# Turned scores for two more blocks, and narrow products on constants at the start, in a gated cross-attention and feed-forward kernel

## The chip, the cores and the metric

The kernel runs on one core of a Trainium2 chip. The metric is the device time of one execution in microseconds (us); lower is better. The core's engines work side by side and meet only at semaphores: TensorE (PE, matrix products, with its weight loads listed apart as PEld), VectorE (DVE), ScalarE (ACT), GpSimd (POOL), and SyncE (SP), which issues the DMAs.

## The reference, cut to what matters

x has 4 x 1024 rows of 256, the context 4 x 64 rows of 256, W is 256 x 256, and the feed-forward part has 768 hidden columns with integer weights.

```
ex = layernorm(x) @ W.T + b
eother = ctx @ W.T + b
align = softmax(einsum('bld,bmd->blm', ex, eother))
x = x + tanh(g_xattn) * einsum('blm,bmd->bld', align, ctx)
n = layernorm(x)
gate = n @ wg.T ; up = n @ wu.T          # wg, wu, wd = integers / 127
x = x + tanh(g_ffn) * ((silu(gate) * up) @ wd.T)
```

## The kernel before, in words

The 4096 rows are 32 tiles of 128, in nine blocks of 2, 2, 4, 4, 4, 4, 4, 4, 4 tiles (blocks 0 to 8). The kernel is written by hand: each engine has one list of instructions in a fixed order, with semaphore waits between them. It is a pipeline over blocks. In step k of the main loop TensorE does, in this order: gate and up products of block k for hidden chunks 0 and 1 (`gate_up(k, 0)`, `gate_up(k, 1)`, L1023), the scores of block k+3, for blocks up to 3 the transposes of the probabilities of block k+2, `gate_up(k, 2)`, the products of probabilities and context of block k+2 (`attend`, L985), `gate_up(k, 3)` to `gate_up(k, 5)`, and the down products of block k (`down`, L1037). In steps 1 and 2 the block k+2 (3 and 4) is attended, and the block k+3 (4 and 5) is scored. A chunk's products may start when ScalarE has read the gate bank of two chunks earlier (`silu`, L374) and VectorE the up bank (`h_of`, L748).

Scores exist in two forms:

- Plain (`score`, L929): for each tile the 128 columns of x are the stationary operand and 64 columns of keys the moving one, in two products of float32, each done as two in the trace. A block of four tiles makes 16 products in the trace; the result has rows on the partitions, as VectorE needs it.
- Turned (`score_turned`, L942, blocks 6, 7 and 8): the keys (64 columns) are the stationary operand, and two tiles of x at a time the moving one, 256 columns; two such products sit side by side in the two halves of the array. The result is transposed, so VectorE copies it to SBUF (`copy_scores_T`, L657), and TensorE turns it back by two transposes (`turn_back`, L949).

After the scores, `row_max` (L639, L647, L650) on VectorE, the exponentials on ScalarE (L327) and the split of the probabilities on VectorE prepare the attention of the next step. The small arithmetic of the two layer norms is done on GpSimd (`pool_factors`, L520 to L553). For blocks 2 and 3 (`SHARED_NORM`) the second normalisation of the four tiles is shared: ScalarE does tiles 0 and 1 (`normalise`, L355), VectorE tiles 2 and 3 (`normalise_last`, L726). ScalarE makes the high half of each activation of the hidden layer (L380), and GpSimd the low half (`h_low`, L506).

Scores of blocks 3 and later are written to the bank `out_ps[1]`, which is also where the down products of tiles 2 and 3 of a block go. Blocks 0 and 1 have two tiles and use `out_ps[0]` alone.

At the start TensorE has little to do and waits for data. There it makes products on constants (`keep_warm`, L1065): 7 before the first data, 1 later, 2 after the scores of blocks 0 and 1, and 3 after the transposes of block 0's probabilities. Each has a stationary operand of 128 x 128 and 512 moving columns of float16, and nobody reads the result.

Of the kernel before, what the change touches and what calls it, by code (L numbers as in the profile page):

```python
# [7 lines left out]
F16 = mybir.dt.float16  # L8
# [6 lines left out]
P = 128  # L15
# [18 lines left out]

SPREAD = (6, 7)

TURNED_FROM = 6

SHARED_NORM = (2, 3)

def gated_cross_attention_and_ffn(nc, x, x_T, ctx_T_in, ctx_m_in, W_laid, w_gate, w_up, w_down,
                                  w_gate_low, w_up_low, w_down_low, shape, out):
    B, S, D, M, HID = shape
    DC = D // P
    HC = HID // P
    NB = len(BLOCK_TILES)
    FIRST = [sum(BLOCK_TILES[:k]) for k in range(NB + 1)]
# [6 lines left out]
    with ExitStack() as stack:  # L55
# [6 lines left out]
        def sem(name):  # L62
            return stack.enter_context(nc.semaphore(name))
# [84 lines left out]
        warm = sb("warm", [P, BLOCK // 2], F32)  # L148
# [8 lines left out]
        up_ps = [psum("up_ps0"), psum("up_ps1")]  # L157
        out_ps = [psum("out_ps0"), psum("out_ps1")]
        att_ps = [psum("att_ps0"), psum("att_ps1")]
# [18 lines left out]
        gate_free, up_free, out_free = sem("gate_free"), sem("up_free"), sem("out_free")  # L178
# [406 lines left out]
        def _(dve):  # L585
# [66 lines left out]
            def copy_scores_T(a):  # L652
                dve.wait_ge(sT_done, a - TURNED_FROM + 1)

                if a > TURNED_FROM:
                    dve.wait_ge(s_done, a)
                v.tensor_copy(scores_T[:], out_ps[1][:, 0:BLOCK // 2]).then_inc(sT_copied, 1)  # L657
# [87 lines left out]
            def h_of(k, c):  # L745
                n = BLOCK_TILES[k] * P
                dve.wait_ge(gate_free, 6 * k + c + 1)
                v.scalar_tensor_tensor(out=h32[:, c, 0:n], in0=up_ps[c % 2][:, 0:n], scalar=H_SCALE / (LN_SCALE * QUANT),  # L748
                                       in1=silu[:, c % 2, 0:n], op0=ALU.mult, op1=ALU.mult).then_inc(up_free, 1)
# [90 lines left out]
            for k in range(1, NB):  # L840
                next1, next2, next3, next4 = k + 1 < NB, k + 2 < NB, k + 3 < NB, k + 4 < NB
                pairs = BLOCK_TILES[k + 2] // 2 if next2 else 0
                add_ffn(k - 1)
                if next2:
                    attention_factor(k + 2)
                late = k + 2 >= PROBS_MOVED_FROM
                h_of(k, 0)
                h_of(k, 1)
                if k + 1 in SHARED_NORM:
                    normalise_last(k + 1)  # L850
                if TURNED_FROM <= k + 3 < NB:
                    copy_scores_T(k + 3)
                if k == LAST:
                    find_wide_weights()
                h_of(k, 2)
                if pairs:
                    add_attention(k + 2, 0)
                if pairs and k > 1:
                    add_attention(k + 2, 1)
                h_of(k, 3)  # L860
                if pairs and k == 1:
                    add_attention(k + 2, 1)
                if late and next3:
                    row_max(k + 3, out_ps[1])
                elif pairs:
                    norm_stats2(k + 2, 0)
                    if late:
                        norm_stats2(k + 2, 1)
                h_of(k, 4)
                if pairs and not late:  # L870
                    norm_stats2(k + 2, 1)
                if next1 and k + 1 >= MOVED_FROM:
                    x_low(k + 1)
                h_of(k, 5)
                if late and next3:
                    norm_stats2(k + 2, 0)
                    norm_stats2(k + 2, 1)
                if next3 and not late:
                    row_max(k + 3, out_ps[1])
                if k + 1 < MOVED_FROM:  # L880
                    x_low(k + 1)
                if next4:
                    norm_stats1(k + 4, tiles=(0, 1))
                if not next1:
                    dve.wait_ge(wide_sum, 1)
                    v.tensor_copy(wide_flag[:], att_ps[0][0:1, 0:1]).then_inc(flag_set, 1)
                if next4:
                    norm_stats1(k + 4, tiles=(2, 3))
                elif k < LAST:
                    largest_weight(k - LAST + 3)  # L890
                if next3:
                    split_probs(k + 3)
# [26 lines left out]
        def _(pe):  # L919
            mm = nc.tensor.matmul  # L920
# [13 lines left out]
            def score_turned(a):  # L934
                pe.wait_ge(xT_in[a], 16)

                pe.wait_ge(out_free, FIRST[a - 3])
                x_of = xT[:, FIRST[a] * D:FIRST[a + 1] * D].rearrange("p (t g c i) -> p t g c i", g=2, c=DC, i=P)
                b = batch_of(a, 0)
                for c in range(DC):  # L940
                    for g in range(2):
                        last = mm(out_ps[1][g * M:(g + 1) * M, 0:BLOCK // 2].rearrange("p (t i) -> p t i", i=P),  # L942
                                  key_T[:, c, b * M:(b + 1) * M], x_of[:, :, g, c], start=(c == 0), stop=(c == DC - 1))
                last.then_inc(sT_done, 1)

            def turn_back(a):
                pe.wait_ge(sT_copied, a - TURNED_FROM + 1)
                for t in range(MAX_TILES // 2):
                    last = nc.tensor.transpose(out_ps[1][:, BLOCK // 2 + t * P:BLOCK // 2 + (t + 1) * P], scores_T[:, t * P:(t + 1) * P], ident[:])  # L949
                last.then_inc(s_done, 1)  # L950
# [112 lines left out]
            def keep_warm(n, bank):  # L1063
                for _ in range(n):
                    mm(bank[:], warm[:].bitcast(F16)[:, 0:P], warm[:].bitcast(F16), start=True, stop=True)  # L1065

            pe.wait_ge(warm_set, 1)
            keep_warm(7, att_ps[1])
            pe.wait_ge(W_in, 16)
            gram_half(0, 0, hi=D + 1)  # L1070
            pe.wait_ge(w_mean_set, 1)
# [20 lines left out]
            pe.wait_ge(key_copied, 1)  # L1092
            score(0)
            score(1, gate_ps[0])
            keep_warm(2, up_ps[0])
            pe.wait_ge(ident_set, 2)
            transpose_probs(0)
            keep_warm(3, up_ps[0])
            pe.wait_ge(ctxm_in[0], 16)

            pe.wait_ge(s_added, 1)
# [38 lines left out]
            for k in range(1, NB):  # L1140
                next1, next2, next3 = k + 1 < NB, k + 2 < NB, k + 3 < NB
                late = k + 2 >= PROBS_MOVED_FROM
                gate_up(k, 0)
                gate_up(k, 1)
                if next3:

                    pe.wait_ge(s_added, k + 3)
                    if k + 3 >= TURNED_FROM:
                        score_turned(k + 3)
                    else:  # L1150
                        score(k + 3, out_ps[1])
                if next2 and not late:
                    transpose_probs(k + 2)
                gate_up(k, 2)
                if TURNED_FROM <= k + 3 < NB:
                    turn_back(k + 3)
                if next2:

                    if 0 < k < 6:
                        pe.wait_ge(ctx_split, batch_of(k + 2, 0) + 1)  # L1160
                    attend(k + 2)
                gate_up(k, 3)
                if k in SPREAD:
                    down(k, 0)
                gate_up(k, 4)
                if not next1:
                    pe.wait_ge(wide_col, 1)
                    mm(att_ps[0][0:1, 0:1], w_wide[:], ones_col[:], start=True, stop=True).then_inc(wide_sum, 1)
                gate_up(k, 5)
                if next1:  # L1170
                    if k + 1 < MOVED_FROM:
                        pe.wait_ge(x1_ready, FIRST[k + 3] // 2)
                        t2(k + 1)
                    if k == 2 and k + 3 < TURNED_FROM:
                        for c in range(4):
                            down(k, c, (0, 1))

                        pe.wait_ge(s_added, k + 4)
                        for c in range(4):
                            down(k, c, (2, 3))  # L1180
                        down(k, 4)
                        down(k, 5)
                    else:

                        if next3 and late:
                            pe.wait_ge(s_added, k + 4)
                        for c in range(1 if k in SPREAD else 0, HC):
                            down(k, c)
                else:

                    pe.wait_ge(gate_free, 6 * k + 5)
                    for c in range(HC - 2):
                        down(k, c)
                    for j in range(BLOCK_TILES[k]):
                        for c in range(HC - 2, HC):
                            down(k, c, (j,))

            with pe.If(weights_are_wide(pe)):
                pe.wait_ge(out_free, TILES)
                pe.wait_ge(wf_ready, 3)  # L1200
                with pe.Fori(0, TILES) as t:
# [12 lines left out]
                    for c in range(HC):  # L1214
                        last = mm(out_ps[0][:, 0:D], h32[:].rearrange("p c n -> p (c n)")[:, c * P:(c + 1) * P], wdF_T[:, c],
                                  start=(c == 0), stop=(c == HC - 1))
# [58 lines left out]
```

## Time and profile before

| what | value |
|---|---|
| median of 3 runs | 175.28 us (174.32 to 175.54) |
| profiled execution, its own time | 174.86 us |
| span of the profiled execution | 173.1 us |
| mean granted TensorE clock | 0.996 |
| busy: PE, PEld, DVE, ACT, POOL | 163.8, 107.7, 119.1, 117.5, 94.5 us |

The span reaches from the first to the last instruction; the execution's time is 1.76 us longer. "Busy" is the sum of the times in which an engine had an instruction at work; matmuls are pipelined, so a busy TensorE can still have short waits in it, which show only as a step between two starts that is longer than the usual one.

### The profile page before, as it was taken

Reading aid. Unit: us, or ns where it says so; the run is one execution under the profiler, and the core shown is the slowest. Engines: PE = TensorE matmul, PEld = TensorE weight load, DVE = VectorE, ACT = ScalarE, POOL = GpSimd, SP = SyncE. Lnnn points to the kernel's source line nnn. Section 1 sums busy time; section 2 is a strip of 40 time slices with the busy share of each in tenths; the row PEclk is TensorE's granted clock in tenths of the full one; section 3 lists DMA queues with packets and bytes.
Section 4 is the critical chain, followed back from the end, with each engine's and each line's share of the span. In section 5 each row is a group of like instructions: output and inputs, shape, how many; then the busy total and the mean of one; then the engine's idle time right before and its main releaser. Section 6 shows DMA issues by size and latency. Waiting matters only on the chain.

```text
span 173.1 us, 3231 instructions
## 1 busy us (share of the span) xinstructions
PE 163.8 (95%) x1071; PEld 107.7 (62%) x1071; DVE 119.1 (69%) x315; ACT 117.5 (68%) x252; POOL 94.5 (55%) x217
## 2 busy tenths in 40 slices
PE   7999897999999999999999999999999999999980
PEld 3868686777665484548564865476557545753660
DVE  2859979767976997589738983898499534853440
ACT  3454996985986776977697788678876178426510
POOL 2100538864369577556784767278546865606620
PEclk9999999999999999999999999999999999999998
DMA  5999999940020082106120523042404320620012
GB/s 173 348 310 300 408 409 408 423 158 0 0 71 24 0 123 82 69 4 121 31 120 4 110 43 127 0 82 46 146 4 79 73 90 4 121 121 0 0 31 94
DMA packets 21344, 20.59 MB, mean 119 GB/s; under 512 B 16080, under 2 KB 17360, under 8 KB 21328
## 3 DMA queue, kind: packets, MB, share of 16 engines
q1 hardware_dynamic: 21328, 20.39, 37.7%
q8 instruction: 9, 0.15, 0.4%
q14 instruction: 7, 0.06, 0.1%
HBM read 12.39 MB, written 4.19 MB: 96 GB/s over the span
## 4 chain that ended last, share of the span: by engine, by line
PE 67%; ACT 14%; DVE 9%; POOL 5%; issue 3%; DVEq 0%; POOLq 0%
PE gate_ps L1023 19%; PE up_ps L1023 18%; PE out_ps L1037 16%; DVE h L748 3%; PE att_ps L985 3%; ACT hhi L380 3%; POOL hlo L506 3%; ACT silu L374 2%; PE att_ps L1065 2%; PE out_ps L942 2%; ACT probs L327 2%; DVE y_sb L760 1%; DVE row_lo L735 1%; PE gate_ps L1045 1%; ACT row_hi L364 1%
## 5 line engine op out<-in xcount | busy, mean ns | idle before, releaser
L506 POOL TENSOR_TENSOR hlo<-h,hhi 128x512 f16<-128x512 f32 (+1 forms) x54 | 59.8, 1112 | 42.6 <-ACT hhi L380 42.5
L748 DVE SCALAR_TENSOR_TENSOR h<-up_ps,silu 128x512 f32<-128x512 f32 (+1 forms) x54 | 34.0, 629 | 31.3 <-ACT silu L374 31.0
L380 ACT CAST hhi<-h 128x512 f16<-128x512 f32 (+1 forms) x54 | 30.7, 568 | 22.6 <-DVE h L748 22.6
L1037 PE MATMUL out_ps<-wd_T,hhi 128*128 128x256 f16 x180 | 40.6, 273 | 1.3 <-POOL hlo L506 1.3
L1037 PE MATMUL out_ps<-wd_T,hlo 128*128 128x256 f16 x180 | 40.5, 273 | 0.0
L374 ACT ACTIVATE silu<-gate_ps 128x512 f32<-128x512 f32 (+1 forms) x54 | 29.4, 546 | 14.4 <-PE up_ps L1023 14.4
L1023 PE MATMUL gate_ps<-xhi,wg_T 128*128 128x512 f16 (+1 forms) x108 | 29.6, 356 | 1.1 <-ACT xhi L369 0.5
L1023 PE MATMUL up_ps<-xlo,wu_T 128*128 128x512 f16 (+1 forms) x108 | 29.6, 355 | 0.0
L1023 PE MATMUL gate_ps<-xlo,wg_T 128*128 128x512 f16 (+1 forms) x108 | 29.6, 355 | 0.0
L1023 PE MATMUL up_ps<-xhi,wu_T 128*128 128x512 f16 (+1 forms) x108 | 29.5, 355 | 0.0
L1037 PEld LDWEIGHTS out_ps<-wd_T,hhi 128*128 128x128 f16 x180 | 17.6, 98 | 6.2 <-POOL hlo L506 3.0
L1037 PEld LDWEIGHTS out_ps<-wd_T,hlo 128*128 128x128 f16 x180 | 17.6, 98 | 2.9
L1023 PEld LDWEIGHTS up_ps<-xlo,wu_T 128*128 128x128 f16 x108 | 10.6, 98 | 10.2
L1023 PEld LDWEIGHTS gate_ps<-xlo,wg_T 128*128 128x128 f16 x108 | 10.6, 98 | 10.2
L1023 PEld LDWEIGHTS up_ps<-xhi,wu_T 128*128 128x128 f16 x108 | 10.5, 97 | 10.2
L355 ACT ACTIVATE xn<-xs,shift,rsqrt 128x256 f32<-128x256 f32 x26 | 15.4, 596 | 0.6 <-POOL shift L553 0.6
L760 DVE SCALAR_TENSOR_TENSOR y_sb<-out_ps,out_coef,xs 128x256 f32<-128x256 f32 x30 | 12.4, 471 | 4.4 <-PE out_ps L1037 4.4
L1023 PEld LDWEIGHTS gate_ps<-xhi,wg_T 128*128 128x128 f16 x108 | 9.0, 98 | 10.3 <-issue 5.2
L327 ACT ACTIVATE probs<-scores,neg_max 128x64 f32<-128x64 f32 x32 | 10.8, 339 | 1.6 <-DVE neg_max L647 1.5
L704 DVE SCALAR_TENSOR_TENSOR xs<-att_ps,attn_coef,xs 128x256 f32<-128x256 f32 x28 | 11.6, 475 | 0.0
L720 DVE BATCH_NORM_STATS2 stats<-xs 128x6 f32<-128x256 f32 x32 | 11.4, 412 | 0.0
L593 DVE BATCH_NORM_STATS2 stats<-xs 128x6 f32<-128x256 f32 x32 | 11.4, 411 | 0.0
(151 smaller groups left out, 222.3 us busy)
## 6 DMA issues: line engine op xcount, KB each, us to landing
xs<-in_x SPq DMA_DIRECT2D x7, 512.0 KB, 11.1
xT<-in_x_T SPq DMA_DIRECT2D x7, 512.0 KB, 11.8
out_y<-y_sb SPq DMA_DIRECT2D x6, 512.0 KB, 2.6
wg_int<-in_w_gate SPq DMA_DIRECT2D x1, 768.0 KB, 17.4
wu_int<-in_w_up SPq DMA_DIRECT2D x1, 768.0 KB, 18.1
wd_int<-in_w_down SPq DMA_DIRECT2D x1, 768.0 KB, 18.9
xs<-in_x SPq DMA_DIRECT2D x2, 256.0 KB, 3.2
xT<-in_x_T SPq DMA_DIRECT2D x2, 256.0 KB, 4.4
```

Source lines behind the costliest of these rows:

```text
L327: last = nc.scalar.activation(probs[:, h, j], scores[:, h, j], ACT.Exp, bias=neg_max[:, h, j:j + 1], accum_out=prob_sum[:, h, j:j + 1])
L355: nc.scalar.activation(xn2[:, j], x_tile(FIRST[a] + j), ACT.Identity, bias=shift[:, 1, j:j + 1], scale=rsqrt[:, 1, j:j + 1]).then_inc(xn2_ ...
L374: nc.scalar.activation(silu[:, c % 2, 0:n], gate_ps[c % 2][:, 0:n], ACT.Silu, scale=1.0 / (LN_SCALE * QUANT)).then_inc(gate_free, 1)
L380: nc.scalar.copy(hhi[:, c, 0:n], h32[:, c, 0:n]).then_inc(hhi_ready, 1)
L506: nc.gpsimd.tensor_tensor(hlo[:, c, 0:n], h32[:, c, 0:n], hhi[:, c, 0:n], ALU.subtract).then_inc(hlo_ready, 1)
L593: v.bn_stats(stats[:, half, at + j], x_tile(FIRST[k] + j)).then_inc(bn1_done, 1)
L704: last = v.scalar_tensor_tensor(out=x_tile(FIRST[a] + j), in0=banks[j if a == 0 else pair][:, (0 if a == 0 else j % 2 * D):(D if a == 0 el ...
L720: last = v.bn_stats(stats[:, 1, j], x_tile(FIRST[a] + j))
L748: v.scalar_tensor_tensor(out=h32[:, c, 0:n], in0=up_ps[c % 2][:, 0:n], scalar=H_SCALE / (LN_SCALE * QUANT), in1=silu[:, c % 2, 0:n], op0=A ...
L760: v.scalar_tensor_tensor(out=y_sb[:, k % 2, j * D:(j + 1) * D], in0=y_bank(k, j)[:, y_cols(k, j)], scalar=out_coef[:, 0:1], in1=x_tile(FIR ...
L1023: last = mm(bank[:, 0:w].rearrange("p (j t) -> p j t", t=P), w_T[:, d, c * P:(c + 1) * P], half[:, k % 2, 0:BLOCK_TILES[k], d], start=(n = ...
L1037: last = mm(y_bank(k, j)[:, y_cols(k, j)], half[:, c, j * P:(j + 1) * P], wd_T[:, c], start=(c == 0 and n == 0 and first), stop=(c == HC - ...
```

## The change

It does three things.

1. `TURNED_FROM` goes from 6 to 4, so that the scores of blocks 4 and 5 (steps 1 and 2 of the loop) take the turned form as well. Their `score_turned` doesn't wait for `out_free`. In steps 1 and 2, whose next block is in `SHARED_NORM`, the transposes back come after `gate_up(k, 3)` and not after `gate_up(k, 2)`. With `TURNED_FROM` at 4, step 2 also leaves the special order of its down products (tiles 0 and 1 of chunks 0 to 3 first, then a wait for the scores of block 5 to be read, then tiles 2 and 3) and takes the common one: first the wait, then chunk after chunk with all four tiles.
2. VectorE's `copy_scores_T(k + 3)` stands ahead of `normalise_last(k + 1)`. For steps 1 and 2 it is a new instruction in that place; from step 3 on there is no `normalise_last`, so nothing moves there.
3. The 7, 2 and 3 products on constants become 28, 8 and 12 products of 128 columns each, with a stationary operand of 128 x 64, written to 64 partitions. The single one between them stays as it is.

```diff
-TURNED_FROM = 6
+TURNED_FROM = 4
...
                 h_of(k, 0)
                 h_of(k, 1)
+                if TURNED_FROM <= k + 3 < NB:
+                    copy_scores_T(k + 3)
                 if k + 1 in SHARED_NORM:
                     normalise_last(k + 1)
-                if TURNED_FROM <= k + 3 < NB:
-                    copy_scores_T(k + 3)
...
             def score_turned(a):
                 pe.wait_ge(xT_in[a], 16)
-                pe.wait_ge(out_free, FIRST[a - 3])
+                if a > 5:
+                    pe.wait_ge(out_free, FIRST[a - 3])
...
+            def keep_warm_narrow(n, bank, width):
+                for _ in range(n):
+                    for at in range(0, 512, width):
+                        mm(bank[0:M, at:at + width], warm[:].bitcast(F16)[:, 0:M], warm[:].bitcast(F16)[:, at:at + width], start=True, stop=True)
+
             pe.wait_ge(warm_set, 1)
-            keep_warm(7, att_ps[1])
+            keep_warm_narrow(7, att_ps[1], P)
...
             score(1, gate_ps[0])
-            keep_warm(2, up_ps[0])
+            keep_warm_narrow(2, up_ps[0], P)
             pe.wait_ge(ident_set, 2)
             transpose_probs(0)
-            keep_warm(3, up_ps[0])
+            keep_warm_narrow(3, up_ps[0], P)
...
                 gate_up(k, 2)
-                if TURNED_FROM <= k + 3 < NB:
+                if TURNED_FROM <= k + 3 < NB and k + 1 not in SHARED_NORM:
                     turn_back(k + 3)
                 if next2:
...
                     attend(k + 2)
                 gate_up(k, 3)
+                if TURNED_FROM <= k + 3 < NB and k + 1 in SHARED_NORM:
+                    turn_back(k + 3)
                 if k in SPREAD:
                     down(k, 0)
```

## Rows read from the trace of the kernel before

**Rows 1.** The page's chain of work that ended last, shares by engine.

```profile
PE 67%; ACT 14%; DVE 9%; POOL 5%; issue 3%; DVEq 0%; POOLq 0%
```

**Rows 2.** Busy time by stretch: length, then each engine, clock, DMA share, GB/s.

```profile
33.00:46.70 13.70, 12.92 (x112) 10.93 (x111) 10.16 (x31) 11.09 (x28) 7.57 (x24) 1.00 0.25 99
46.70:58.20 11.50, 11.50 (x66) 6.67 (x65) 8.98 (x23) 8.40 (x21) 8.22 (x23) 1.00 0.12 36
```

**Rows 3.** Timeline of PE, step 1: start, us, what, count [idle before <- releaser].

```profile
37.47 0.38 PE L1023 MATMUL gate_ps<-xhi,wg_T 128*128 128x256 f16 x2
...
40.69 0.38 PE L1023 MATMUL gate_ps<-xhi,wg_T 128*128 128x256 f16 x2
...
41.87 0.38 PE L1023 MATMUL gate_ps<-xhi,wg_T 128*128 128x256 f16 x2
...
46.28 0.28 PE L1037 MATMUL out_ps<-wd_T,hhi 128*128 128x256 f16 x1 [0.32 <-POOL hlo L506]
```

**Rows 4.** Timeline of PE, step 2.

```profile
50.18 1.89 PE L929 MATMUL out_ps<-key_T,xT 128*128 128x64 f32 x16
51.91 0.59 PE L1023 MATMUL gate_ps<-xhi,wg_T 128*128 128x512 f16 x2
...
57.62 0.59 PE L1023 MATMUL up_ps<-xlo,wu_T 128*128 128x512 f16 x2
58.21 0.59 PE L1023 MATMUL gate_ps<-xhi,wg_T 128*128 128x512 f16 x2
```

**Rows 5.** Timeline of PE, step 3, whose scores are turned.

```profile
68.72 1.08 PE L942 MATMUL out_ps<-xT,key_T 128*64 128x256 f32 x8
69.73 0.61 PE L1023 MATMUL gate_ps<-xhi,wg_T 128*128 128x512 f16 x2
...
71.47 0.38 PE L949 MATMUL out_ps<-ident,scores_T 128*128 128x128 f32 x2
```

**Rows 6.** Timeline of DVE, steps 1 and 2.

```profile
40.12 0.42 DVE L748 SCALAR_TENSOR_TENSOR h<-up_ps,silu 128x256 f32<-128x256 f32 x1 [0.97 <-ACT silu L374]
...
41.30 0.42 DVE L748 SCALAR_TENSOR_TENSOR h<-up_ps,silu 128x256 f32<-128x256 f32 x1
...
52.04 0.69 DVE L748 SCALAR_TENSOR_TENSOR h<-up_ps,silu 128x512 f32<-128x512 f32 x1 [1.18 <-ACT silu L374]
53.08 1.28 DVE L726 TENSOR_SCALAR xn<-xs,rsqrt,shift 128x256 f32<-128x256 f32 x2 [0.35 <-POOL shift L553]
55.21 0.69 DVE L748 SCALAR_TENSOR_TENSOR h<-up_ps,silu 128x512 f32<-128x512 f32 x1 [0.84 <-ACT silu L374]
...
57.38 0.68 DVE L748 SCALAR_TENSOR_TENSOR h<-up_ps,silu 128x512 f32<-128x512 f32 x1
```

**Rows 7.** Groups by form, DVE's copy of turned scores: busy, mean ns.

```profile
L657 DVE COPY scores_T<-out_ps 128x256 f32<-128x256 f32 x3 | 1.2, 414 | 0.0
```

**Rows 8.** Timeline of ACT, step 2, the probabilities of block 4.

```profile
51.90 0.61 ACT L339 CAST probs_T<-probs_T 128x512 fp32r<-128x512 f16 x1
```

**Rows 9.** Timeline of PE, the start.

```profile
1.17 3.17 PE L1065 MATMUL att_ps<-warm 128*128 128x512 f16 x7 [1.17 <-DVE warm L776]
4.13 2.27 PE L1045 MATMUL gate_ps<-W_rows 128*128 128x257 f32 x10
...
10.51 0.59 PE L1065 MATMUL up_ps<-warm 128*128 128x512 f16 x2
11.20 0.54 PE L959 MATMUL att_ps<-ident,probs 128*64 128x128 f32 x2
11.58 0.81 PE L1065 MATMUL up_ps<-warm 128*128 128x512 f16 x3
12.39 0.67 PE L976 MATMUL att_ps<-ctx_m,probs_F 64*128 64x256 f32 x2
...
13.42 0.41 PE L959 MATMUL att_ps<-ident,probs 128*64 128x128 f32 x2
13.66 1.47 PE L1052 MATMUL up_ps<-ctx_T,gram 128*128 128x192 f32 x8
```

## Prediction, made before the changed kernel was run

> **What bounds the kernel now.** I read the page's chain of waits first [rows 1]: TensorE holds 67% of it, so a shorter TensorE list looks like time won. But the share is a mean over stages, so next I read busy time by stretch around the two steps that change [rows 2]. From 33.0 to 46.7 (step 1) TensorE was busy 12.92 of 13.70 us, from 46.7 to 58.2 (most of step 2) 11.50 of 11.50. Last I read the timelines of single engines there, since busy time hides short waits.
>
> Step 1 is not TensorE's. It is a block of two tiles: a chunk of gate and up products has eight products of 256 columns, four pairs of 0.22 us, 0.87 us in all. Chunk 4 starts at 40.69 and is through at 41.56, yet chunk 5 starts at 41.87 [rows 3]: 0.31 us late. The only thing it can wait for is h of chunk 3 on VectorE, 41.30 to 41.72 [rows 6]. The step's last down products then wait for GpSimd until 46.28 [rows 3]. So in step 1 ScalarE, VectorE and GpSimd set the pace, TensorE follows.
>
> Step 2 looks full. But at 57.62 a pair of products starts, a pair of 512 columns takes 0.43 us (the step from one row to the next elsewhere in this stage), and chunk 5 starts at 58.21 and not at 58.05 [rows 4]. VectorE's h of chunk 3 ran 57.38 to 58.06 [rows 6]. So TensorE catches up with the VectorE chain exactly there: 0.16 us of waiting, in an engine that the view calls 100% busy. What TensorE saves in step 2 ahead of 58.21 is to be counted against that meeting point.
>
> **The change part by part.** The sum is made against the profiled execution, 174.86 us (span 173.1 and 1.76 around it), which lies 0.42 below the median of the runs, 175.28; I add the difference to the median.
>
> *Turned scores on TensorE.* Plain scores of a block take 51.91 - 50.18 = 1.73 us [rows 4]. Turned ones take 69.73 - 68.72 = 1.01 us, and the two transposes back about 0.2 (0.38 for two whose tails overlap what follows, as the tails do everywhere) [rows 5]. TensorE saves 1.73 - 1.01 - 0.2 = about 0.5 us in each of two steps, less the joints (say 0.1 each, an estimate): 0.4 us each, 0.8 in all, if TensorE were the bound in both.
>
> *Step 1, what becomes of it.* The scores of block 4 end some 0.7 us earlier, but the next chunk 2 starts at 37.47 [rows 3] behind ScalarE's and VectorE's first chunk of the step, and these don't depend on scores of block 4. The transposes back fall between chunks 3 and 4: they push chunk 4 from 40.69 to 40.8 or 40.9, and chunk 5 has 0.31 us of slack in front. Gain 0; loss 0 as long as the pair costs under 0.3 + 0.1. The scores are read by VectorE only at the end of the step, so turning back is never late.
>
> *Step 2, what becomes of it.* Chunk 2 can start at 51.2 in place of 51.91; its h of chunk 0 (before 52.04 in the list, long through) doesn't hold it. Attention of block 4 needs ScalarE's copy, over at 52.51 [rows 8]; TensorE gets there at about 52.7, so it stays free of a wait, by 0.2 us. Chunk 3 ends at 55.6, transposes back to 55.8, then chunk 4 needs h of chunk 2, which VectorE makes from 55.21 to 55.90 behind a wait for ScalarE [rows 6]; that ScalarE work hangs on GpSimd's shift (the normalisation at 53.08 waited for it [rows 6]), not on TensorE. So chunk 4 starts at 56.0 and ends at 57.75, and chunk 5 still waits for h of chunk 3 at 58.06, hence 58.21 again. The saved 0.4 us becomes a wait of nearly 0.5. Gain 0, at best the 0.05 to 0.1 by which VectorE's adds of the attention might run a bit sooner; they follow h of chunk 2 in VectorE's list, so I count nothing.
>
> From 58.21 on TensorE has no such gaps until past 120, so what isn't won by 58.21 isn't won.
>
> *The copy on VectorE.* Two more copies of 0.41 us [rows 7]. In step 1 the copy goes between h of chunk 1 and the normalisation; VectorE then idles 0.97 us before h of chunk 2 at 40.12 [rows 6], so it is hidden with 0.6 to spare. In step 2 h of chunk 1 starts at 52.04 and runs 0.69, and the normalisation starts at 53.08 after 0.35 us of idling for GpSimd's shift. The copy takes 0.41 with the usual overlap of 0.08 at the joint, so it ends when the shift comes: hidden, with no reserve. If it is 0.1 late, the normalisation (1.28 us, to 54.4) still has 0.84 us of idle time behind it [rows 6]. The copy being ahead of the normalisation means that only VectorE's own two tiles wait for it. Cost 0. What is queued behind the copy's wait for the turned products is h of chunk 2; those products end at 51.3 and so never hold it.
>
> *The dropped wait and the down order in step 2.* The scores of block 5 are read by VectorE right after h of chunk 3, so from about 58.0 to 58.9; the down products start at 59.9. Waiting for them first costs nothing, and by the common order chunk 3's low half is needed 1.3 us later than before. 0. If reading came after 59.9, each tenth would be a tenth at the end.
>
> *Narrow products at the start.* The columns are the same: 28 x 128 = 7 x 512. The seven wide ones ran from 1.17 to 4.13, 0.42 us each, at half the speed of later ones (0.22 us each: 0.81 for three against 0.59 for two) [rows 9]; the lower of the two clock levels (1.2 GHz) before, the upper (2.4) after. The clock came up during the first W products, after the seven. The first W products follow at 4.13 with no idle time, so the seven are on the path. Behind the two at 10.51 there are 0.26 us until the transposes at 11.20 (10.51 + 0.43 = 10.94), behind the three at 11.58 there are 0.16 us until 12.39. What a product with 64 stationary and 128 moving columns in float16 takes in a row is not in the trace. From below: a quarter of a wide one, 0.054 us at the upper level and 0.106 at the lower; then nothing changes. From above: the products of L959 have the same shape in float32, and two of them take 13.66 - 13.42 = 0.24 us, 0.12 each [rows 9]. By 0.12: 28 x 0.014 = +0.4, then 8 x 0.12 = 0.96 against 0.43, less the 0.26 of slack, +0.27, then 12 x 0.12 = 1.44 against 0.65, less 0.16, +0.63: together +1.3 us. But float32 moves columns at half pace (192 columns every 0.16 us at L1052 [rows 9], so 128 in 0.11), and only 0.01 of the 0.12 is left over. So I take about 0.06 us: 8 cost 0.05 more and 12 cost 0.07 more, both within the slack. 0, with +1.3 as the upper end.
>
> One rule speaks against it. The Trainium skill, "TensorE: Matmul & The Clock Gate", section "Back-to-back issue gap", gives about 81 ns per product for a sustained stream of load and product at 128 columns; no row here shows such a stream. An estimate by that page: 8 take 0.65 (inside the slack), 12 take 0.97 against 0.65, less 0.16 of slack, so the sum would be +0.2 and not 0.
>
> Sum: 0 (turned) + 0 (copy) + 0 (order) + 0 (narrow) = 174.86 for an execution like the profiled one, 175.3 as a median.
>
> **The rivals.** *A, TensorE's saving arrives.* If the meeting at 58.21 is softer than it looks (VectorE's chain moves forward with the attention products, or part of step 1 does wait on TensorE), the end moves by up to 0.4 + 0.4 = 0.8: 174.5. For it: the chain of waits calls TensorE the holder of step 2 from 46.28 on. Against it: the 0.16 us before 58.21, and the waits of step 1.
>
 It decides if the lower level lasts beyond 4.4; against it speaks that the columns moved and the gaps are unchanged. The same mechanism could take the clock down again around 10 to 13, where the other 20 are. This is the slower side.
>
> *C, narrow products are slow in a row.* The price above, between 0.12 a piece and the slack: +0.2 to +1.3, 175.5 to 176.6. It decides from 0.085 us a piece (8) and 0.07 (12), where the slack is used up. All that follows on the path (attention of block 0, keys of the other batches, the weight casts) comes later by it.
>
> *D, the change doesn't do what it says:* the copy on VectorE, with no reserve in step 2, comes late and pushes h of chunk 2 and all after it. By the 0.84 us of idle time behind the normalisation this needs more than 0.8 us of delay; I give it nothing of its own.
>
> **How the numbers follow.** Forecast (nothing moves, 174.9 to 175.6) 0.5; A 0.17; C 0.2; B 0.13. The likeliest time is 175.3. The range from 174.0 to 176.9 holds the forecast, A with the lower edge of what the runs of before spread over (174.32), and C with its upper end; it leaves B out. About 1% (1.75 us) is what a measurement of this kernel can tell from no change. Faster than 173.5 nothing above gives; 0.05 for what I don't see. Slower than 177.0: B, 0.12 (and a rest of C). Within 1%: 0.83.
>
> **What would show it in the changed profile.** Chunk 5 of step 2 starting at about 58.2 behind VectorE's h of chunk 3, with a TensorE step of about 0.45 us too much in front: the forecast. A start at 57.8 or before: A. W products at a step of more than 0.22 us past 4.5: B. The distance from one narrow product to the next, and whether the transposes at 11.20 and the attention at 12.39 start later: C. TensorE's scores in steps 1 and 2 at 1.0 us, and VectorE idle before its normalisation in step 2 gone: the turned part as sized. The prediction is wrong if the path from 33 to 58 turns out to lead through the scores, or if the start shifts by more than 0.3 us.

## The result

| | median | runs |
|---|---|---|
| before | 175.08 us | 19, 174.32 to 176.37 |
| changed | 173.95 us | 19, 173.20 to 174.75 |

The ratio is 0.9926 (95% interval 0.9906 to 0.9945): faster by 0.74%, some 1.3 us (the two medians differ by 1.13), where no change was forecast. The profiled execution took 173.20 us with a span of 171.4, against 174.86 and 173.1. It is the fastest of the 19 changed ones, so the 1.7 us between the two profiles are more than the change is worth on average.

**Up to the last addition nothing was won.** The timeline of PE of the changed kernel, step 1, then step 2 (columns as in [rows 3]):

```profile
35.09 1.08 PE L943 MATMUL out_ps<-xT,key_T 128*64 128x256 f32 x8
36.11 0.66 PE L968 MATMUL att_ps<-ident,probs_hl 128*128 128x128 f32 x4
37.49 0.38 PE L1024 MATMUL gate_ps<-xhi,wg_T 128*128 128x256 f16 x2 [0.72 <-DVE h L748]
...
40.57 0.38 PE L950 MATMUL out_ps<-ident,scores_T 128*128 128x128 f32 x2
40.79 0.38 PE L1024 MATMUL gate_ps<-xhi,wg_T 128*128 128x256 f16 x2
...
41.89 0.38 PE L1024 MATMUL gate_ps<-xhi,wg_T 128*128 128x256 f16 x2
...
46.30 0.28 PE L1038 MATMUL out_ps<-wd_T,hhi 128*128 128x256 f16 x1 [0.32 <-POOL hlo L506]
...
50.30 1.08 PE L943 MATMUL out_ps<-xT,key_T 128*64 128x256 f32 x8
51.31 0.60 PE L1024 MATMUL gate_ps<-xhi,wg_T 128*128 128x512 f16 x2
...
55.71 0.38 PE L950 MATMUL out_ps<-ident,scores_T 128*128 128x128 f32 x2
56.05 0.59 PE L1024 MATMUL gate_ps<-xhi,wg_T 128*128 128x512 f16 x2
...
57.34 0.59 PE L1024 MATMUL up_ps<-xlo,wu_T 128*128 128x512 f16 x2
58.21 0.59 PE L1024 MATMUL gate_ps<-xhi,wg_T 128*128 128x512 f16 x2 [0.28 <-DVE h L748]
```

The scores take 1.0 us, and each stage that they free ends at the time it had before: 37.49, 41.89, 46.30 and 58.21 against 37.47, 41.87, 46.28 and 58.21 [rows 3, 4]. The saving stands as waits, with their releaser named. VectorE's copy lies where it was put, and the normalisation behind it doesn't move (53.08 in [rows 6]):

```profile
52.67 0.41 DVE L657 COPY scores_T<-out_ps 128x256 f32<-128x256 f32 x1
53.09 1.28 DVE L726 TENSOR_SCALAR xn<-xs,rsqrt,shift 128x256 f32<-128x256 f32 x2
```

The start, PE of the changed kernel, answering to [rows 9]: the narrow products run at 0.106 and, later, 0.056 us each, and what follows starts within 0.04 us of before.

```profile
1.17 3.04 PE L1071 MATMUL att_ps<-warm 128*64 128x128 f16 x28 [1.17 <-DVE warm L776]
4.14 2.23 PE L1046 MATMUL gate_ps<-W_rows 128*128 128x257 f32 x10
...
10.57 0.63 PE L1071 MATMUL up_ps<-warm 128*64 128x128 f16 x8
11.17 0.54 PE L960 MATMUL att_ps<-ident,probs 128*64 128x128 f32 x2
11.64 0.86 PE L1071 MATMUL up_ps<-warm 128*64 128x128 f16 x12
12.43 0.70 PE L977 MATMUL att_ps<-ctx_m,probs_F 64*128 64x256 f32 x2
```

**The gain lies behind the last addition.** VectorE's last addition and SyncE's four last stores, first before, then changed (SPq rows are the time SyncE spends issuing):

```profile
168.19 0.48 DVE L760 SCALAR_TENSOR_TENSOR y_sb<-gate_ps,out_coef,xs 128x256 f32<-128x256 f32 x1
167.48 3.40 SPq L277 DMA_DIRECT2D out_y<-y_sb  x4
168.33 2.07 SPq L277 DMA_DIRECT2D out_y<-y_sb  x1
```

```profile
168.15 0.48 DVE L760 SCALAR_TENSOR_TENSOR y_sb<-gate_ps,out_coef,xs 128x256 f32<-128x256 f32 x1
167.43 1.80 SPq L277 DMA_DIRECT2D out_y<-y_sb  x4
168.28 0.45 SPq L277 DMA_DIRECT2D out_y<-y_sb  x1
```

The last addition is 0.04 us earlier, the four stores are issued in 1.80 and not 3.40 us: 1.6 of the 1.7 us of span. It is all in the third store, 2.07 us against 0.45; below, a store is called held when its issue takes that much longer. Busy time by stretch shows the hole in the DMAs (last two columns: DMA share, GB/s), before and changed:

```profile
169.00:169.50 0.50, 0.00 (x0) 0.00 (x0) 0.00 (x0) 0.00 (x0) 0.00 (x0) 1.00 0.37 125
169.50:170.00 0.50, 0.00 (x0) 0.00 (x0) 0.00 (x0) 0.00 (x0) 0.00 (x0) 1.00 0.00 0
```

```profile
169.00:169.50 0.50, 0.00 (x0) 0.00 (x0) 0.00 (x0) 0.00 (x0) 0.00 (x0) 1.00 0.79 264
169.50:170.00 0.50, 0.00 (x0) 0.00 (x0) 0.00 (x0) 0.00 (x0) 0.00 (x0) 1.00 0.79 264
```

The DMA list has one more thing there. Before, 168.25 to 172.0, beside the stores' packets:

```profile
q1 hardware_dynamic: 576, 0.52, 41.8%
q8 instruction: 1, 0.02, 2.6%
```

It is one transfer of 16 KB of instructions, which starts at 168.48 and takes 1.55 us. It ends at 170.03, and the held store's issue ends 0.37 us later. In the changed kernel the like transfer starts at 164.2, when no store is under way. The changed kernel has 24 more products and 24 more weight loads on TensorE (1095 against 1071 each), 48 records: 36 pairs from the narrow products, less 12 pairs from the turned scores. That made theory F: the length of TensorE's list decides when this transfer falls, and the transfer holds the store. Its rivals were T (turned scores give the gain) and N (half-width products give it, through the clock).

### The profile page after: what moved, and what is told of

Its sections match the earlier page's. It is cut to its first block, busy times and chain, and to the rows that moved or that the text cites. A ratio compares the mean times of both kernels' runs of the same rounds, so it can differ in the third digit from the quotient of the medians.

```text
span 171.4 us, 3282 instructions
## 1 busy us (share of the span) xinstructions
PE 163.2 (95%) x1095; PEld 107.9 (63%) x1095; DVE 119.7 (70%) x317; ACT 117.4 (68%) x252; POOL 94.3 (55%) x217
## 4 chain that ended last, share of the span: by engine, by line
PE 61%; ACT 15%; DVE 12%; POOL 6%; issue 4%; DVEq 0%
PE gate_ps L1024 16%; PE out_ps L1038 16%; PE up_ps L1024 16%; DVE h L748 4%; ACT hhi L380 3%; ACT silu L374 3%; PE att_ps L986 2%; PE out_ps L943 2%; PE att_ps L1071 2%; DVE xs L704 2%; POOL hlo L506 2%; ACT probs L327 2%; DVE stats L593 2%; ACT xn L355 2%; DVE y_sb L760 1%
```

## The experiments

Each ratio is against the kernel before in the same session. "Records" counts TensorE's products and loads against before.

**1. Each part alone, and the count alone.** e1: narrow products only (+72). e2: turned scores only (-24).

```diff
 # e1, on the kernel before
-            keep_warm(7, att_ps[1])            # likewise the 2 and the 3
+            keep_warm_narrow(7, att_ps[1], P)
 # e2, on the changed kernel
-            keep_warm_narrow(7, att_ps[1], P)  # likewise the 2 and the 3
+            keep_warm(7, att_ps[1])
```

> Only the narrow products on constants of the change; scores as before. Theory F (the tail): the profiled gain lies behind VectorE's last addition, where SyncE's third of the last four stores took 2.07 us to issue before and 0.45 after, beside a 16 KB instruction transfer that starts at 168.5 us before and at 164.2 after; which of the two happens depends on how many instructions TensorE has in its list. This kernel has 72 more records on TensorE than before (36 loads and 36 products), so the transfer falls before 165 us, the third store issues in 0.45 us, and the time is about 1.3 us under before (ratio 0.992 to 0.994). Theory T (turned scores give the gain): equal to before, ratio 1.000. Theory N (half-width products on constants give it, by the clock): ratio 0.993, with the products after 4.1 us earlier than before by about 1 us at the last addition.

> Only the turned scores of blocks 4 and 5 with the copy ahead and the common order of step 2's down products; the products on constants wide as before. 24 records fewer on TensorE. Theory F: the last addition stands within 0.1 us of before; the 16 KB transfer comes even later than 168.5 or not at all; if it still falls on the stores the ratio is 1.000, if it falls behind them 0.992. Theory T: ratio 0.993, and the last addition over 1 us earlier. Theory N: 1.000.

e3: neither turned scores nor half-width products, but the changed kernel's number of records (+48), by products split in four at full width. e4: the turned scores and 16 of the narrow products, with the old number of records.

```diff
 # e3, on the kernel before
+            def keep_warm_split(n, bank, width):
+                for _ in range(n):
+                    for at in range(0, 512, width):
+                        mm(bank[:, at:at + width], warm[:].bitcast(F16)[:, 0:P], warm[:].bitcast(F16)[:, at:at + width], start=True, stop=True)
-            keep_warm(7, att_ps[1])
+            keep_warm_split(7, att_ps[1], P)
-            keep_warm(2, up_ps[0])
+            keep_warm_split(1, up_ps[0], P)
+            keep_warm(1, up_ps[0])
 # e4, on the changed kernel
-            keep_warm_narrow(7, att_ps[1], P)
+            keep_warm_narrow(4, att_ps[1], P)
+            keep_warm(3, att_ps[1])
-            keep_warm_narrow(2, up_ps[0], P)
+            keep_warm(2, up_ps[0])
-            keep_warm_narrow(3, up_ps[0], P)
+            keep_warm(3, up_ps[0])
```

> The kernel before, with the 7 wide products and one of the two later ones split in four of 128 columns each at full width (128 x 128 stationary): 24 more products and 24 more loads, the same number of records on TensorE as the changed kernel, and nothing else of the change. Theory F: the transfer at about 164 us, the third store in 0.45 us, ratio 0.992 to 0.994. Theories T and N (which needs the half width): 1.000, or up to 1.001 for the slower pace of the split products.

> The changed kernel with only 4 of its first 7 products on constants split in four narrow ones and the later ones wide: turned scores, some half-width products, and exactly as many records on TensorE as before. Theory F: the transfer at about 168.5 us again, the third store held for about 2 us, ratio 1.000. Theory T: 0.993. Theory N: between 0.993 and 1.000, as the clock comes up.

| kernel | records | median | ratio (95%) | transfer at | four stores issued in |
|---|---|---|---|---|---|
| e1 | +72 | 174.57 | 0.9975 (0.9950 to 0.9999) | 163.2 | 1.80 |
| e2 | -24 | 175.50 | 1.0026 (1.0000 to 1.0052) | 168.4 | 3.37 |
| e3 | +48 | 173.93 | 0.9924 (0.9896 to 0.9951) | 164.3 | 1.79 |
| e4 | 0 | 175.27 | 1.0018 (0.9992 to 1.0045) | 169.0 | 3.24 |

e3 has the whole gain without turned scores and without half width, e4 has both kinds of part and no gain. T falls with e2 and e4, N with e3. What e3 still shares with the change is that products are split; e5 below has the gain without that. e1 was less fast than expected, though its profile has the short stores; see group 3.

**2. What asks for the transfer, and does it hold the store.** e5: TensorE's branch over the general path (for wide weights) is left out, together with the path itself; the kernel then covers only narrow weights. e6, e7: e3's split for 4 (+24) and 1 (+6) of the first seven. e8: before again.

```diff
 # e5, on the kernel before
-            with pe.If(weights_are_wide(pe)):
-                pe.wait_ge(out_free, TILES)
...
 # e6 (e7: 1 and 6)
-            keep_warm(7, att_ps[1])
+            keep_warm_split(4, att_ps[1], P)
+            keep_warm(3, att_ps[1])
```

> The kernel before without TensorE's last block: TensorE neither reads the flag of wide weights nor branches over the general path (which this kernel lacks on TensorE; the other engines keep theirs). Everything up to the last addition is unchanged. Theory F1 (TensorE's taken branch over the general path asks for the 16 KB of instructions at its target, when that target isn't loaded yet, and that transfer meets the stores): no transfer at 168 to 169 us, the third store issues in about 0.45 us, ratio 0.992 to 0.994. Theory F2 (the transfer is the regular next block, asked for at a fixed place in the list, branch or no branch): transfer and hold of the store stay, ratio 1.000. Theory S (the third store is held by something of SyncE's own or of the store queue, and the transfer only happens beside it): 1.000.

> The kernel before with 4 of the first 7 products on constants split in four at full width: 24 more records on TensorE. In the three kernels that were free of the hold the transfer came at record 2210 or 2211 of TensorE. Here that record is 47 from the end, at about 165.9 us, so the transfer comes at 166 to 167, over before the third store at 168.3: ratio 0.992 to 0.994. If instead the place of the transfer has no threshold of this kind, anything up to 1.000.

> The kernel before with one of the first 7 products on constants split in four: 6 more records on TensorE. Record 2211 is then passed at about 166.8 us. By the threshold the transfer starts at about 167 and ends at 168.2 to 168.6, so it only grazes the stores: hold of the third store between 0 and 1.5 us, ratio 0.993 to 1.000. If the hold is all there (2 us), the transfer isn't asked for at that record but by the branch at 167.4.

> The kernel before once more, as it is, for a second trace of it. Theory F: the transfer at 168.5 us and the third store held for about 2 us again, ratio 1.000. If the hold is chance, it's there in some traces only.

| kernel | records | median | ratio (95%) | transfer at | four stores issued in |
|---|---|---|---|---|---|
| e5 | no branch | 173.70 | 0.9922 (0.9898 to 0.9945) | none | 1.80 |
| e6 | +24 | 174.66 | 0.9985 (0.9950 to 1.0020) | 167.6 | 2.49 |
| e7 | +6 | 174.90 | 0.9993 (0.9962 to 1.0024) | 169.4 | 2.83 |
| e8 | 0 | 175.41 | 1.0022 (0.9993 to 1.0052) | 168.7 | 3.71 |

The issue of the stores in e5, then e8, and the one store that is held in e6 (its second) and in e8 (its third):

```profile
168.24 1.80 SPq L277 DMA_DIRECT2D out_y<-y_sb  x4
```

```profile
167.65 3.71 SPq L277 DMA_DIRECT2D out_y<-y_sb  x4
168.50 2.38 SPq L277 DMA_DIRECT2D out_y<-y_sb  x1
```

```profile
168.07 1.12 SPq L277 DMA_DIRECT2D out_y<-y_sb  x1
```

e5 has no transfer at the end, no held store and the whole gain, with the records of before. That fits F1 (the branch asks for the block) and speaks against S (the hold is SyncE's own affair). It doesn't by itself exclude F2 (the block is asked for as the next one of the list), since e5 leaves out the code behind the branch too.

More is in the fourteen profiles (the two kernels and the twelve runs), taken from the start of the last addition in each. "Tail" is the time from there to the end of the span.

| profiles | records | transfer starts | one store held for | tail |
|---|---|---|---|---|
| before, e8, e4, e2 | 0, 0, 0, -24 | +0.29, +0.29, +0.30, +0.30 | 2.07, 2.38, 1.91, 2.05 | 4.88, 5.18, 4.71, 4.86 |
| e7 | +6 | +0.28 | 1.50 | 4.30 |
| e6 | +24 | -0.80 | 1.12 | 3.96 |
| changed, e3, e11, e12 | +48 | -3.93 to -3.77 | none | 3.26 |
| e1, e9, e10 | +72 | -5.20 to -5.06 | none | 3.26 to 3.27 |
| e5 | 0, no branch | none | none | 3.27 |

The tail is 3.26 or 3.27 us in all eight profiles without a held store, and in the other six it is longer by what the store is held. In these six the held issue ends 0.29 to 0.37 us after the transfer has ended, also in e6, where it is the second store. So S falls. From -24 to +6 records the transfer doesn't move against the end of TensorE's work, as it would if a place in the list alone set it: there it looks like the branch's. With 24 records and more it comes before TensorE's last product, so the branch isn't what asks for it, or not at its own place.

The Trainium skill, "Runtime: NRT & Kernel Launch", section "Instruction fetch mechanics", says that instructions come in blocks of 16 KiB and that a taken branch whose target isn't in what is loaded forces a transfer of the target's block. The trace agrees in the size (0.02 MB), and e5's missing transfer fits; but what gets longer here is the issue of SyncE's stores, and TensorE, which branches, has no products left.

My threshold at record 2211 was wrong: e6 should have had the transfer at 166 to 167 and been free; it came at 167.6, and a store was held for 1.12 us. What place in the list asks for the block is open, as is the way in which one 16 KB transfer keeps SyncE from issuing. It doesn't hold every issue: e6's first store was issued in 0.33 us, wholly inside the transfer (167.60 to 168.83), and of the nine profiles in which the issue of a transposing DMA at 147 to 149 us overlaps a transfer, six have it at its usual 1.24 to 1.26 us and three at 1.32 to 1.51.

**3. The spread, width, and repeats.** e9: all 12 products split at full width, scores as before (+72). e10: e1 again. e11: the changed kernel again. e12: the changed kernel with its narrow products at full width.

```diff
 # e9 on e1, e12 on the changed kernel
-                        mm(bank[0:M, at:at + width], warm[:].bitcast(F16)[:, 0:M], warm[:].bitcast(F16)[:, at:at + width], start=True, stop=True)
+                        mm(bank[:, at:at + width], warm[:].bitcast(F16)[:, 0:P], warm[:].bitcast(F16)[:, at:at + width], start=True, stop=True)
```

> The kernel before with all 12 products on constants split in four of 128 columns at full width (128 x 128 stationary): 72 more records on TensorE, as with the narrow products alone, whose ratio was 0.9975 and not the 0.992 to 0.994 expected. If the half width cost the rest there (by a clock that comes up later), this one is at 0.992 to 0.993. If the count of 72 does (a transfer of instructions that meets something else in some executions), this one is at 0.997 too. Its 8 and 12 later products may be slower in a row than the narrow ones, which would add 0.1 to 0.5 us in front of block 0's attention.

> The narrow products alone once more. If its 0.9975 was real, the ratio is 0.996 to 0.999 again; if it was the draw of the executions, 0.992 to 0.995.

> The changed kernel once more, as it is, for a second trace: ratio 0.992 to 0.994, the transfer of instructions at about 164 us, all four last stores issued within 0.46 us each. If the gain hung on chance, the hold is there in this trace.

> The changed kernel with the stationary operand of its narrow products 128 and not 64 columns wide. Records on TensorE as in the changed kernel. Theory F1: ratio 0.992 to 0.994 as the changed kernel, plus what the later 8 and 12 products take more. If half width delays the clock, this one is faster than the changed kernel by some tenths.

| kernel | records | median | ratio (95%) | four stores issued in |
|---|---|---|---|---|
| e9 | +72 | 173.65 | 0.9898 (0.9863 to 0.9934) | 1.79 |
| e10 | +72 | 174.07 | 0.9923 (0.9895 to 0.9952) | 1.80 |
| e11 | +48 | 174.17 | 0.9921 (0.9896 to 0.9947) | 1.79 |
| e12 | +48 | 173.83 | 0.9898 (0.9860 to 0.9935) | 1.79 |

e11 repeats the result with a second trace. e10 is at 0.9923, so e1's 0.9975 isn't the price of the narrow products. The record of e1's other executions says that they weren't all like the profiled one. Six of its twelve have a mean granted clock of 0.997 or 0.998, as executions with a held store often do, where all 70 of the other kernels whose profile is free of it have 0.999 or 1.000. Five more took over 175.0 us, as only two of those 70 did, both of e10, and one of them is the profile in which TensorE waits for a DMA (last section). That the +72 list lets a transfer meet something in part of its executions would explain it; no trace of e1 shows it, so it stays open. The full width of e9 and e12 is ahead by 0.002 to 0.003, within the intervals: not shown. The split products at full width have the pace of the narrow ones, 0.056 us each (e9, e12). No version stands clear of the changed kernel, and e3 equals it with less.

## Why the prediction was wrong

Right, with their numbers: step 1 and step 2 aren't led by TensorE, and the saving turns into waits (chunk 5 at 58.21, as forecast; chunk 4 at 56.05 against 56.0; chunk 2 at 51.31 against 51.2). e2 confirms the part by itself: no gain, at most a small loss. The copy hidden: 53.09. The down order: free (the down products of step 2 start at 59.93 in both). The narrow products' pace: 0.056 against "about 0.06"; neither the transposes nor the attention of block 0 was pushed by more than 0.04 us, so the trace doesn't bear out the estimate by the 81 ns of the Trainium skill, "TensorE: Matmul & The Clock Gate", section "Back-to-back issue gap". Rivals A and C didn't happen. The median, 173.95, is nearer to A's 174.5 than to the forecast, but that is chance: the meeting at 58.21 didn't move.

Wrong: the term "0 (narrow)". It priced the products by their time on TensorE's path and by nothing else. Their number moved TensorE's list by 72 records (48 with the turned scores), the 16 KB block at the end of the list came before the stores and not beside them, and the issue of the last four stores took 1.80 in place of 3.40 us. The term should have been near -1.6 for an execution like the profiled one; the median moved by 1.1. e4, with the old number of records, has no gain (1.0018). Behind it stands a second slip in the same sum: I took what lies behind the last addition as a constant, with the 1.76 us around the span, and never opened the timeline of SyncE there. The store of 2.07 us between three of 0.33 to 0.43 was in the trace of before, and would have made a rival: "the hold goes, -1.6 us". The claim that what isn't won by 58.21 isn't won holds to 168.2 and not to the end.

Rival B had a real price and the wrong cause. The moment at which the clock comes up does move the end, but it moves from execution to execution of the same kernel (last section), and its latest is in e12, at full width.

## What to carry to other kernels

When a change alters the number of instructions of an engine, it can also move that engine's instruction transfers; before crediting the change, run a control that has the same number of instructions and nothing else of it. Read the end of the timeline on every queue, not only the chain of compute: one issue that takes five times its neighbours is a price that an unrelated edit may remove or bring. And look at what the lists of the other engines still hold behind the last stores: here, leaving out TensorE's last branch and the path behind it took 1.3 us off the median.

## What the runs showed that was not expected

**The clock comes up at another moment in each execution.** The W products after the first seven (L1045 or L1046) show it: at the upper level (2.4 GHz) all ten take about 2.2 us; each that still runs at the lower (1.2 GHz) takes twice its share. Before, e5 and e12:

```profile
4.13 2.27 PE L1045 MATMUL gate_ps<-W_rows 128*128 128x257 f32 x10
```

```profile
4.13 3.13 PE L1045 MATMUL gate_ps<-W_rows 128*128 128x257 f32 x10
```

```profile
4.13 3.68 PE L1046 MATMUL gate_ps<-W_rows 128*128 128x257 f32 x10
```

Their last additions start at 168.19, 168.96 and 169.56. Over the fourteen profiles the trace's first record of the full granted clock starts at 3.91 to 7.17 us, and the W products take 2.23 to 3.68 us. The last addition moves with them, by up to 1.4 us: in thirteen profiles it starts 161.7 to 161.8 us after the last W product has ended, whatever the kernel. TensorE had run the same columns without idle time from 1.17 us on in each. Two profiles of before have the rise at 4.42 and 4.88, two of the changed kernel at 3.91 and 5.68 (last additions at 168.15 and 169.02, times 173.20 and 174.17). So it can make much of the spread of 1.5 to 2 us of one kernel's executions, and can be as large as this change; its share in the executions without a trace isn't shown.

**An instruction transfer may meet other DMAs too.** In e10 one ran from 66.1 to 67.1 us beside the transposing DMA of the low halves. That DMA landed 5.25 us after its issue began, where the same one took 3.1 to 3.7 in the other thirteen profiles, and TensorE waited for it once, which no other profile has. The last addition stands at 170.41, some 0.8 us behind what the late clock explains. One profile alone has it, so the cause isn't shown (PE of e10):

```profile
68.30 0.60 PE L1023 MATMUL gate_ps<-xlo,wg_T 128*128 128x512 f16 x2 [0.61 <-DMA xlo<-row_lo]
```
